# Gathered rows transposed three units further on in each group, and seven groups written out per loop turn

## The chip, the cores and the metric

The kernel runs on one core of a Trainium2 chip. The metric is the device time of one execution in microseconds, the median of repeated runs.

## What is computed

For 64 sequences of 128 tokens: an embedding of rank 16 raised to 1024 channels, a selective state-space layer on its layer norm, and a linear layer with tensorwise fp8 rounding on the next layer norm; both are residual. Cut to what matters:

```python
h = lora_down[input_ids] @ lora_up                       # (64, 128, 1024)
x = layernorm(h)
xp = x @ x_proj_w.T                                      # dt_in (32) | B (16) | C (16)
dt = softplus(dt_in @ dt_proj_w.T + dt_proj_b)
dA, dBx = exp(dt[..., None] * A), dt[..., None] * B * x[..., None]
for t in range(128):                                     # the scan
    state = dA[t] * state + dBx[t]
    y[t] = (state * C[t]).sum(-1)
h = h + y + D * x
out = h + (fp8(layernorm(h)) @ fp8(weight.T)) * scales + bias
```

## The kernel before

There are three stages: `setup_stage` (weights of rank 16), `scan_stage` (embedding, scan and first residual, nearly all of the time) and `ffn_stage` (the fp8 layer). The change touches `scan_stage` alone.

**Groups, units, granules.** The 64 sequences go in 16 groups of 4. A group is 64 units (`UNITS`): 8 blocks of 128 channels, 4 blocks of 4 states, 2 pairs of sequences. Two units are a granule, so a group has 32 granules. For each unit, in this order over the engines:

- ScalarE writes the decays `da` of a granule, four exponentials (`exp_a`, L506), at most four granules ahead of the scan.
- TensorE writes the input of the scan into one of two halves of the PSUM tile `slot` (`trans`, L625, four matmuls that the profile shows as eight). `trans(u)` waits for scan u-2.
- VectorE runs the scan (`scan`, L794) into one of eight places of `hs`.
- GpSimd multiplies a granule by C (`cmul`, L419).
- TensorE turns and sums the result into `yp` (`reduce_n`, L654). In its program `reduce_n(u-6)` stands right behind `trans(u)` (`LAG`), and it waits for GpSimd's granule.

**Jobs between the units.** What the next channels or the next group need is put between units by tables: `PE_Z`, `PE_X`, `PE_U` (matmuls for dt, for x and the transposes of u, for each of the four pairs of channel blocks), `ACT_SP` (`softplus`, L456 to L460, which waits for `z_job`), `DVE_MAX` and `DVE_UX` (dt and u), `ACT_UT`. A key is the unit (PE, DVE) or granule (ACT, POOL) behind which the job stands. The engines take their instructions in the order of the program, so a job that waits holds back all that stands behind it on its engine.

**The gathered rows.** For the next group GpSimd gathers 4 x 128 rows of `lora_down` (`gather`, behind granules 1 and 2), splits them into bf16 parts `est` (`split_job`, behind granule `POOL_SPLIT` = 4, last instruction L380), and TensorE transposes these (`er_job(g+1, 0)`, L684, behind unit `PE_E` = 11). ScalarE copies the result (`et_out`, L477), TensorE makes a product from it (`g_job`, behind unit `PE_G` = 13), VectorE the variance (`variance`, L824 and L827, behind `DVE_VAR` = 13), ScalarE rounds that off (`variance_out`), and GpSimd makes the reciprocal root and the second split (`rstd_job`, behind granule `POOL_RSTD` = 8), which TensorE transposes behind unit `PE_R`. The maxima of the first residual (`h2_far`, L833) stand behind four units of VectorE (`DVE_FAR`).

**The loop.** `groups` (L318) writes the first group and the last by themselves and puts the 14 between them into one loop on each engine:

```python
body(0, False)
with engine.Fori(1, GROUPS - 1) as g:
    body(g, False)
body(GROUPS - 1, True)
```

At the end of a group ScalarE has 64 small activations more (`diagonal`, L526, behind granules 31, 0, 1 and 2), and behind granule 3 it copies `et` (`et_turn`, L496), for which TensorE's first residual of the new group waits (`residual(g, 0)`, L638, at unit 6).

Of the kernel before, what the change touches and what calls it, by code (L numbers as in the profile page):

```python
# [21 lines left out]
GROUPS = BATCH // GB  # L22
# [30 lines left out]
K_GRANULES = GRANULES // KT  # L53

LAG = 6
NDA, NHS = 4, 8
CHAIN = 15


PE_Z = {2: 1, 16: 2, 30: 3, 44: 4}  # L60
PE_X = {6: 1, 20: 2, 34: 3, 48: 4}
PE_U = {8: 1, 22: 2, 36: 3, 50: 4}
PE_E, PE_G, PE_R, PE_C, PE_B = 11, 13, 25, 27, 53
ACT_SP = {2: 1, 9: 2, 16: 3, 23: 4}
ACT_UT = {6: 1, 13: 2, 20: 3, 27: 4}
ACT_ET, ACT_E, ACT_VAR, ACT_R, ACT_C = 3, 7, 9, 14, 15
ACT_Y = {1: 6, 5: 7, 9: 0, 13: 1, 17: 2, 21: 3, 25: 4, 29: 5}
ACT_STATS = {5: 0, 6: 1, 7: 2, 8: 3}
DVE_MAX = {4: 1, 18: 2, 32: 3, 46: 4}
DVE_UX = {6: 1, 20: 2, 34: 3, 48: 4}  # L70
DVE_VAR = 13
DVE_FAR = {9: 0, 10: 1, 11: 2, 12: 3}
POOL_GATHER = {1: (0, 1), 2: (2, 3)}
ACT_B = 29
ACT_DIAG = {31: (0, 1), 0: (2, 3), 1: (4, 5), 2: (6, 7)}
POOL_SPLIT, POOL_RSTD = 4, 8


def static(g, value):
    return isinstance(g, int) and g == value  # L80
# [186 lines left out]
def scan_stage(nc, d, s):  # L267

    with ExitStack() as ctx:
# [48 lines left out]
        def groups(engine, body):  # L318

            body(0, False)  # L320
            with engine.Fori(1, GROUPS - 1) as g:
                body(g, False)
            body(GROUPS - 1, True)

        @block.sync
# [123 lines left out]
        def _(act):  # L449
            def softplus(p):  # L450

                act.wait_ge(z_full, p + 1)
                if not static(p, 0):
                    act.wait_ge(dt_ready, p)
                view = pp[:, :].rearrange("p (j t) -> p j t", j=2)
                nc.scalar.activation(ez[:, :, :], view, ACT.Relu, bias=knee[:, :], scale=-1.0).then_inc(sp_a, 1)  # L456
                act.wait_ge(sp_a, p + 1)
                nc.scalar.activation(ez[:, :, :], ez[:, :, :], ACT.Exp, bias=knee[:, :], scale=-1.0).then_inc(sp_b, 1)
                act.wait_ge(sp_b, p + 1)
                nc.scalar.activation(ez[:, :, :], ez[:, :, :], ACT.Ln, bias=1.0).then_inc(sp_ready, 1)  # L460

            def u_out(p, side):

                act.wait_ge(u_full, p + 1)
                if not (isinstance(p, int) and p < 2):
                    act.wait_ge(v_full, p * PAIR_UNITS - PAIR_UNITS)
                nc.scalar.activation(ut[:, side, :, :], pp[:, :].rearrange("p (r c) -> p r c", r=4), ACT.Copy).then_inc(ut_ready, 1)  # L467
# [12 lines left out]
            def variance_out(ahead):  # L480

                act.wait_ge(vsum_ok, ahead + 1)
                nc.scalar.activation(var[:, 1, :], vsum[:, :], ACT.Relu).then_inc(var_ready, 1)
# [67 lines left out]
            def body(g, last):  # L551
                for gi in range(GRANULES):
# [15 lines left out]
                    if gi == ACT_VAR and not last:  # L568
                        variance_out(g + 1)
                    if gi in ACT_SP and not (last and ACT_SP[gi] == PAIRS):  # L570
                        softplus(g * PAIRS + ACT_SP[gi])
                    if gi in ACT_UT and not (last and ACT_UT[gi] == PAIRS):
                        u_out(g * PAIRS + ACT_UT[gi], ACT_UT[gi] % 2)
                    if last:
# [36 lines left out]
        def _(pe):  # L611
            def trans(g, u):

                k, n, pr = u // K_UNITS, (u // 2) % NQ, u % 2
                if u < K_UNITS:
                    pe.wait_ge(diag_ready, g * K_UNITS + (u + 1))
                if u % PAIR_UNITS == 0:
                    pe.wait_ge(ut_ready, g * PAIRS + (u // PAIR_UNITS + 1))
                if not (static(g, 0) and u < 2):
                    pe.wait_ge(scanned, g * UNITS + (u - 1))  # L620
                for half in range(2):
                    for bp in range(2):
                        rows = slice(HALF * bp, HALF * bp + HALF)
                        to = slot[:, u % 2, bp * GT:(bp + 1) * GT].rearrange("p (n t) -> p n t", n=4)
                        m = nc.tensor.matmul(to[:, :, half * HALF:(half + 1) * HALF],  # L625
                                             ut[rows, (k // 2) % 2, 2 * pr + half, (k % 2) * P:(k % 2 + 1) * P],
                                             diag[rows, 2 * pr + half, 4 * n:4 * n + 4, :], start=True, stop=True)
                m.then_inc(v_full, 1)
# [15 lines left out]
            def reduce_n(g, u):  # L644

                k, pr = u // K_UNITS, u % 2
                if u % K_UNITS == 0:
                    residual(g, k)
                pe.wait_ge(p_ready, g * GRANULES + (u // 2 + 1))
                for bp in range(2):  # L650
                    b = 2 * pr + bp
                    for n in range(4):
                        c = (bp * 4 + n) * SEQ
                        m = nc.tensor.matmul(yp[:, k % 2, b * P:(b + 1) * P], hs[:, u % NHS, c:c + SEQ], ident[:, :],  # L654
                                             start=False, stop=u % K_UNITS == K_UNITS - 1 and n == 3, is_transpose=True,
                                             skip_group_check=True)
                m.then_inc(r_done, 1)

            def z_job(p, q, e):
                for j in range(2):  # L660
                    c = W_Z + (2 * (q % PAIRS) + j) * P
                    m = nc.tensor.matmul(pp[:, j * GT:(j + 1) * GT], wst[:, c:c + P], e[:, 1, :], start=True, stop=True)  # L662
                m.then_inc(z_full, 1)

            def x_job(p, q, e):
                pe.wait_ge(dt_ready, p + 1)
                for j in range(2):
                    c = W_X + (2 * (q % PAIRS) + j) * P
                    m = nc.tensor.matmul(pp[:, j * GT:(j + 1) * GT], wst[0:STACK, c:c + P], e[0:STACK, 1, :], start=True, stop=True)
                m.then_inc(x_full, 1)  # L670

            def u_job(p):
                pe.wait_ge(ux_ready, p + 1)
                for r in range(4):
                    for j in range(2):
                        m = nc.tensor.transpose(pp[:, (2 * r + j) * P:(2 * r + j + 1) * P],  # L676
                                                ux[:, j, r * P:(r + 1) * P], ident[:, :])
                m.then_inc(u_full, 1)
# [30 lines left out]
            def body(g, last):  # L709
                for u in range(UNITS):  # L710
                    trans(g, u)
                    if u >= LAG:
                        reduce_n(g, u - LAG)
                    elif not static(g, 0):
                        reduce_n(g - 1, UNITS + u - LAG)

                    if u in PE_Z and PE_Z[u] == 1:
                        pe.wait_ge(b_ready, g + 1)
                        z_job(g * PAIRS + 1, 1, etn)
                    if u in PE_Z and PE_Z[u] == 2:  # L720
                        if last:
# [3 lines left out]
                        z_job(g * PAIRS + 2, 2, et)  # L725
                    if u in PE_Z and PE_Z[u] == 3:
                        if last:
# [3 lines left out]
                        z_job(g * PAIRS + 3, 3, et)  # L731
                    if u in PE_Z and PE_Z[u] == 4 and not last:
                        pe.wait_ge(ut_ready, g * PAIRS + 4)
                        z_job(g * PAIRS + 4, 4, etn)
                    if u in PE_X and not (last and PE_X[u] == PAIRS):
                        x_job(g * PAIRS + PE_X[u], PE_X[u], etn if PE_X[u] == PAIRS else et)
                    if u in PE_U and not (last and PE_U[u] == PAIRS):
                        u_job(g * PAIRS + PE_U[u])
                    if last:
# [25 lines left out]
            groups(nc.tensor, body)  # L765
            for u in range(UNITS - LAG, UNITS):
                reduce_n(GROUPS - 1, u)

        @block.vector
        def _(dve):  # L770
# [64 lines left out]
            def body(g, last):  # L835
                for u in range(UNITS):
                    scan(g, u)
                    if u in DVE_MAX and not (last and DVE_MAX[u] == PAIRS):
                        dt_max(g * PAIRS + DVE_MAX[u], DVE_MAX[u] % 2)
                    if u in DVE_UX and not (last and DVE_UX[u] == PAIRS):  # L840
                        u_mul(g * PAIRS + DVE_UX[u], DVE_UX[u] % 2)
                    if u in DVE_FAR and not static(g, 0):
                        h2_far(g - 1, DVE_FAR[u])
                    if last:
                        continue
                    if u == DVE_VAR:
                        variance(g + 1)
# [335 lines left out]
```

## Time and profile before

| | us |
|---|---|
| median of 3 runs | 3061.76 (3060.26 to 3064.26) |
| the profiled execution | 3059.68 |
| its span in the profile | 3057.9 |
| scan stage, first scan to last maxima | 89.8 to 2723 |
| fp8 stage | 2723 to the end |

Engines in the rows below: PE is TensorE (matmuls), PEld its weight loads, DVE VectorE, ACT ScalarE, POOL GpSimd. A row of the timeline gives the start and the length of a run of like instructions, and in brackets the idle time of the engine ahead of it with what ended it. `x2` behind a row means that two instructions are merged. Where two follow each other without a gap, the second starts a little ahead of the profiled end of the first: a scan takes 2.27 us in the profile, and scans that follow each other start 2.19 us apart.

### The profile page before, as it was taken

The numbers are of one execution on the slowest core, as the hardware profiler recorded it, in microseconds if no ns is written. First come the engines' busy times: TensorE is split into PE (matmuls) and PEld (weight loads), VectorE is DVE, ScalarE is ACT, GpSimd is POOL, SyncE is SP. The second block draws the span as 40 slices with busy tenths as digits, with TensorE's granted clock in tenths as the row PEclk, the third lists the DMA queues.
The fourth block names the chain that finished last, engine by engine and source line by source line (L and its number), as shares of the span: only waits on it lengthen the run. The fifth ranks groups of instructions, "written<-read, shape, count | busy, mean of one in ns | idle before, by whom it ended". The sixth has DMA issues, their size and how long they took to land. (4 is left out here: it accounts for less than half of the span.)

```text
span 3057.9 us, 54985 instructions
## 1 busy us (share of the span) xinstructions
PE 2733.7 (89%) x20242; PEld 1911.1 (62%) x20242; DVE 2770.4 (91%) x1662; ACT 2194.6 (72%) x3950; POOL 2618.1 (86%) x923
## 2 busy tenths in 40 slices
PE   2698989899898989898989999898989899949999
PEld 1476767677676667676767666666767676734443
DVE  6799989999999999898989999999989899977776
ACT  3778786878777877878786978777877878634443
POOL 2699989999998989898999999998989898954444
PEclk9999999999999999998999999999989999979999
DMA  4002020202010010202020201010010202026665
GB/s 133 1 2 84 2 85 1 85 1 71 15 57 29 30 55 2 84 2 84 2 84 2 85 1 57 29 56 31 17 69 2 84 2 84 1 83 209 221 220 174
DMA packets 43583, 178.47 MB, mean 58 GB/s; under 512 B 7273, under 2 KB 9073, under 8 KB 35122
## 3 DMA queue, kind: packets, MB, share of 16 engines
q1 hardware_dynamic: 29714, 136.36, 12.2%
q10 hardware_dynamic: 11552, 37.85, 3.9%
q0 software_dynamic: 2048, 0.53, 0.6%
q8 instruction: 187, 3.06, 0.4%
q14 instruction: 82, 0.67, 0.1%
HBM read 106.01 MB, written 67.63 MB: 57 GB/s over the span
## 5 line engine op out<-in xcount | busy, mean ns | idle before, releaser
L419 POOL TENSOR_TENSOR s_hs<-s_hs,cbc 128x2048 f32<-128x2048 f32 x512 | 2306.8, 4546 | 174.5 <-DVE s_hs L794 166.6
L794 DVE TENSOR_TENSOR_SCAN s_hs<-da,slot 128x1024 f32<-128x1024 f32 x1024 | 2256.6, 2265 | 134.3 <-PE slot L625 117.8
L506 ACT ACTIVATE da<-dtt,s_aneg 128x508 f32<-128x508 f32 x2048 | 1286.3, 706 | 117.2 <-DVE s_hs L794 117.2
L625 PE MATMUL slot<-diag,u_tok 64*128 64x256 f32 x8192 | 1197.7, 412 | 107.8 <-DVE s_hs L794 72.5
L654 PE MATMUL yp<-s_ident,s_hs 128*128 128x128 f32 x8192 | 1136.3, 283 | 5.7 <-POOL s_hs L419 4.6
L654 PEld LDWEIGHTS yp<-s_ident,s_hs 128*128 128x128 f32 x8192 | 898.9, 143 | 313.5 <-issue 256.6
L625 PEld LDWEIGHTS slot<-diag,u_tok 64*128 64x128 f32 x8192 | 726.2, 191 | 386.5 <-DVE s_hs L794 201.8
L945 POOL TENSOR_TENSOR w<-v,m 128x1024 f32<-128x1024 f32 x64 | 150.5, 2351 | 181.1 <-DVE m L1092 181.1
L456 ACT ACTIVATE ez<-pp,knee 128x1024 f32<-128x1024 f32 x64 | 71.3, 1114 | 265.0 <-PE pp L662 265.0
L526 ACT ACTIVATE diag<-id,bmat 128x64 f32<-128x64 f32 x1024 | 250.3, 334 | 0.0
L1020 PE MATMUL acc<-s_wq,qt 128*128 128x512 bf16 x1024 | 243.7, 381 | 0.0
L965 ACT ACTIVATE qt<-qp 128x1024 bf16<-128x1024 bf16 x64 | 65.5, 1024 | 136.5 <-PE qp L1011 136.5
L1020 PEld LDWEIGHTS acc<-s_wq,qt 128*128 128x128 bf16 x1024 | 92.5, 98 | 106.3 <-issue 16.3
L1104 DVE SCALAR_TENSOR_TENSOR o<-acc,cm,h_in 128x1024 f32<-128x1024 f32 x64 | 82.2, 1284 | 75.0 <-PE acc L1026 75.0
L684 PE MATMUL pp<-identb,est 128*96 128x128 bf16 x128 | 17.0, 272 | 124.9 <-POOL est L380 124.9
L833 DVE TENSOR_REDUCE s_far<-junk 128x1024 f32 (+1 forms) x64 | 77.2, 1207 | 34.6 <-ACT junk L548 34.0
L477 ACT ACTIVATE et_next<-pp 96x512 bf16<-96x512 bf16 x32 | 19.0, 593 | 124.1 <-PE pp L684 124.1
L467 ACT ACTIVATE u_tok<-pp 128x1024 f32<-128x1024 f32 x64 | 65.3, 1020 | 59.1 <-PE pp L676 59.1
L974 ACT ACTIVATE v<-h_in,nb,sc 128x1024 f32<-128x1024 f32 x64 | 79.4, 1241 | 37.2 <-issue 27.7
L684 PEld LDWEIGHTS pp<-identb,est 128*96 128x96 bf16 x128 | 12.8, 158 | 128.5 <-POOL est L380 105.0
L535 ACT ACTIVATE h2o<-yp 128x512 f32<-128x512 f32 x128 | 73.6, 575 | 24.7 <-PE yp L654 24.7
L803 DVE TENSOR_TENSOR dtt<-pp,ez 128x1024 f32<-128x1024 f32 x64 | 76.8, 1200 | 8.9 <-ACT ez L460 8.9
(153 smaller groups left out, 1477.3 us busy)
## 6 DMA issues: line engine op xcount, KB each, us to landing
cbc<-c_scratch SPq DMA_DIRECT2D x64, 1024.0 KB, 4.9
h_scratch<-h2o SPq DMA_DIRECT2D x16, 2048.0 KB, 7.6
h_in<-h_scratch ACTq DMA_DIRECT2D x64, 512.0 KB, 4.5
out_h<-o SPq DMA_DIRECT2D x64, 512.0 KB, 4.3
s_hs<-in_ffn_wT ACTq DMA_DIRECT2D x8, 512.0 KB, 10.7
s_eraw<-in_lora_down,s_idcur POOLq DMA_INDIRECT x64, 3.6
s_wst<-part SPq DMA_DIRECT2D x6, 129.5 KB
c_scratch<-ct SPq DMA_DIRECT2D x16, 32.0 KB, 1.6
```

The costliest lines, as they stand in the source:

```text
L419: nc.gpsimd.tensor_tensor(h, h, cbc[:, 4 * n:4 * n + 4, :].rearrange("p n (b t) -> p b n t", b=GB), ALU.mult).then_inc(p_ready, 1)
L506: m = nc.scalar.activation(da[:, gi % NDA, :, i, 1:SEQ], dtt[:, (k // 2) % 2, k % 2, :].rearrange("p (b t) -> p b t", b=GB)[:, :, 1:SEQ], ...
L526: m = nc.scalar.activation(diag[:, r, n, :], id2[:, :], ACT.Copy, scale=bmat[:, r, n:n + 1])
L625: m = nc.tensor.matmul(to[:, :, half * HALF:(half + 1) * HALF], ut[rows, (k // 2) % 2, 2 * pr + half, (k % 2) * P:(k % 2 + 1) * P], diag[r ...
L654: m = nc.tensor.matmul(yp[:, k % 2, b * P:(b + 1) * P], hs[:, u % NHS, c:c + SEQ], ident[:, :], start=False, stop=u % K_UNITS == K_UNITS - ...
L794: nc.vector.tensor_tensor_scan(hs[:, u % NHS, :], da[:, (u // 2) % NDA, 2 * (u % 2):2 * (u % 2) + 2, :, :].rearrange("p b n t -> p (b n t) ...
L803: nc.vector.tensor_tensor(dtt[:, side, :, :], pp[:, :].rearrange("p (j t) -> p j t", j=2), ez[:, :, :], ALU.max).then_inc(dt_ready, 1)
L833: nc.vector.tensor_reduce(s["far"][:, bass.ds(at, 1)], junk[:, b % 2, :], AX.X, ALU.max).then_inc(far_done, 1)
L945: nc.gpsimd.tensor_tensor(w[:, j % 2, :], v[:, j % 2, :], m[:, j % 2, :], ALU.add).then_inc(w_ready, 1)
L974: nc.scalar.activation(v[:, j % 2, :], h2[:, j, :], ACT.Identity, bias=nb[:, bass.ds(i * UN + j, 1)], scale=sc[:, bass.ds(i * UN + j, 1)]) ...
L1020: nc.tensor.matmul(acc[:, j % 2, n * HD:(n + 1) * HD], qt[:, j % 2, k, :], wq[:, k, n * HD:(n + 1) * HD], start=k == 0, stop=False)
L1104: nc.vector.scalar_tensor_tensor(o[:, j % OP, :], acc[:, j % 2, :], cm[:, 3:4], h2[:, j, :], ALU.mult, ALU.add).then_inc(o_ready, 1)
```

## The change

Three things are done. The loop on each engine runs 2 turns and holds 7 groups a turn. `er_job(g+1, 0)` goes from behind unit 11 to behind unit 14, and all that depends on it goes along: `g_job` and the variance by 3 units, the rest of the chain by 1 to 3 units or one granule, the jobs of the channel pairs 2 to 4 by 1 to 3 units as well. `split_job`, the gathers, the jobs of pair 1 and the diagonals stay where they are.

```diff
+TURN = 7
-PE_Z = {2: 1, 16: 2, 30: 3, 44: 4}
-PE_X = {6: 1, 20: 2, 34: 3, 48: 4}
-PE_U = {8: 1, 22: 2, 36: 3, 50: 4}
-PE_E, PE_G, PE_R, PE_C, PE_B = 11, 13, 25, 27, 53
-ACT_SP = {2: 1, 9: 2, 16: 3, 23: 4}
-ACT_UT = {6: 1, 13: 2, 20: 3, 27: 4}
-ACT_ET, ACT_E, ACT_VAR, ACT_R, ACT_C = 3, 7, 9, 14, 15
+PE_Z = {2: 1, 19: 2, 33: 3, 45: 4}
+PE_X = {6: 1, 23: 2, 37: 3, 49: 4}
+PE_U = {8: 1, 25: 2, 39: 3, 51: 4}
+PE_E, PE_G, PE_R, PE_C, PE_B = 14, 16, 28, 30, 54
+ACT_SP = {2: 1, 10: 2, 17: 3, 23: 4}
+ACT_UT = {6: 1, 14: 2, 21: 3, 27: 4}
+ACT_ET, ACT_E, ACT_VAR, ACT_R, ACT_C = 3, 8, 10, 15, 16
-DVE_MAX = {4: 1, 18: 2, 32: 3, 46: 4}
-DVE_UX = {6: 1, 20: 2, 34: 3, 48: 4}
-DVE_VAR = 13
-DVE_FAR = {9: 0, 10: 1, 11: 2, 12: 3}
+DVE_MAX = {4: 1, 21: 2, 35: 3, 47: 4}
+DVE_UX = {6: 1, 23: 2, 37: 3, 49: 4}
+DVE_VAR = 16
+DVE_FAR = {10: 0, 11: 1, 12: 2, 13: 3}
-POOL_SPLIT, POOL_RSTD = 4, 8
+POOL_SPLIT, POOL_RSTD = 4, 9
...
             body(0, False)
-            with engine.Fori(1, GROUPS - 1) as g:
-                body(g, False)
+            with engine.Fori(0, (GROUPS - 2) // TURN) as i:
+                for j in range(TURN):
+                    body(i * TURN + (j + 1), False)
             body(GROUPS - 1, True)
```

On TensorE, around the transposes of the gathered rows, the program of a group has before (from `trans(11)` on; the rows with `est` are `er_job`):

```order
L625 MATMUL slot<-diag,u_tok 128x4x64 [waits scanned]
L625 MATMUL slot<-diag,u_tok 128x4x64 x3
L654 MATMUL yp<-s_ident,s_hs 128x128 [waits p_ready]
L654 MATMUL yp<-s_ident,s_hs 128x128 x7
L684 MATMUL pp<-identb,est 96x128 [waits est_ready,ut_ready]
L684 MATMUL pp<-identb,est 96x128 x3
L625 MATMUL slot<-diag,u_tok 128x4x64 [waits scanned]
L625 MATMUL slot<-diag,u_tok 128x4x64 x3
```

and now (from the end of the residual of unit 14 on; the lines are three further down in the file):

```order
L643 MATMUL yp<-s_wst,et 128x128
L657 MATMUL yp<-s_ident,s_hs 128x128 [waits p_ready]
L657 MATMUL yp<-s_ident,s_hs 128x128 x7
L687 MATMUL pp<-identb,est 96x128 [waits est_ready,ut_ready]
L687 MATMUL pp<-identb,est 96x128 x3
L628 MATMUL slot<-diag,u_tok 128x4x64 [waits scanned]
L628 MATMUL slot<-diag,u_tok 128x4x64 x3
```

The wait for `est_ready` now stands behind `trans(14)` and the reduction of unit 8, where it stood behind `trans(11)` and that of unit 5.

On ScalarE, around the softplus of pair 2, the program has before (from `exp_a(9)` on):

```order
L506 ACTIVATE da<-dtt,s_aneg 128x4x127 [waits scanned]
L506 ACTIVATE da<-dtt,s_aneg 128x4x127 x3
L535 ACTIVATE h2o<-yp 128x4x128 [waits r_done]
L483 ACTIVATE var<-vsum 128x4 [waits vsum_ok]
L456 ACTIVATE ez<-pp,knee 128x1024 [waits dt_ready,z_full]
L458 ACTIVATE ez<-ez,knee 128x1024 [waits sp_a]
L460 ACTIVATE ez<-ez 128x1024 [waits sp_b]
L506 ACTIVATE da<-dtt,s_aneg 128x4x127 [waits scanned]
```

and now (the first row is `exp_a(10)`):

```order
L509 ACTIVATE da<-dtt,s_aneg 128x4x127 [waits scanned]
L509 ACTIVATE da<-dtt,s_aneg 128x4x127 x3
L486 ACTIVATE var<-vsum 128x4 [waits vsum_ok]
L459 ACTIVATE ez<-pp,knee 128x1024 [waits dt_ready,z_full]
L461 ACTIVATE ez<-ez,knee 128x1024 [waits sp_a]
L463 ACTIVATE ez<-ez 128x1024 [waits sp_b]
L509 ACTIVATE da<-dtt,s_aneg 128x4x127 [waits scanned]
```

Softplus has moved by one granule, two units, while the `z_job` on TensorE that it waits for (`z_full`) has moved by three units, from behind unit 16 to behind unit 19.

## Rows read from the trace of the kernel before

**Rows 1.** The page: busy time of each engine.
```profile
PE 2733.7 (89%) x20242; PEld 1911.1 (62%) x20242; DVE 2770.4 (91%) x1662; ACT 2194.6 (72%) x3950; POOL 2618.1 (86%) x923
```

**Rows 2.** Waits, 260 to 2560 us: who waited for whom, total, times, longest.
```profile
DVE s_hs L794 <- PE slot L625: 115.1, 46, 4.6
DVE s_far L833 <- ACT junk L548: 17.6, 14, 1.3
...
POOL s_hs L419 <- DVE s_hs L794: 110.9, 41, 5.1
```

**Rows 3.** Timeline of DVE, second and fifteenth group: the variance behind unit 13.
```profile
294.25 0.20 DVE L824 TENSOR_TENSOR eg<-pp,s_eraw 128x64 f32<-128x64 f32 x1
...
2431.47 0.20 DVE L824 TENSOR_TENSOR eg<-pp,s_eraw 128x64 f32<-128x64 f32 x1
```

**Rows 4.** Timeline of DVE, third group, behind a turn of the loop.
```profile
413.26 2.29 DVE L794 TENSOR_TENSOR_SCAN s_hs<-da,slot 128x1024 f32<-128x1024 f32 x1 [2.45 <-PE slot L625]
416.86 4.46 DVE L794 TENSOR_TENSOR_SCAN s_hs<-da,slot 128x1024 f32<-128x1024 f32 x2 [1.30 <-PE slot L625]
...
451.54 2.29 DVE L794 TENSOR_TENSOR_SCAN s_hs<-da,slot 128x1024 f32<-128x1024 f32 x1 [4.45 <-PE slot L625]
455.08 1.22 DVE L833 TENSOR_REDUCE s_far<-junk 128x1024 f32 x1 [1.25 <-ACT junk L548]
...
470.93 4.46 DVE L794 TENSOR_TENSOR_SCAN s_hs<-da,slot 128x1024 f32<-128x1024 f32 x2
```

**Rows 5.** Timeline of PE, third group.
```profile
412.00 1.14 PE L625 MATMUL slot<-diag,u_tok 64*128 64x256 f32 x8 [3.01 <-issue]
...
440.34 1.09 PE L654 MATMUL yp<-s_ident,s_hs 128*128 128x128 f32 x8
448.82 0.66 PE L684 MATMUL pp<-identb,est 128*96 128x128 bf16 x4 [7.39 <-POOL est L380]
```

**Rows 6.** Timeline of POOL, third group: granule 6, then granule 9 and on.
```profile
458.57 4.52 POOL L419 TENSOR_TENSOR s_hs<-s_hs,cbc 128x2048 f32<-128x2048 f32 x1 [5.12 <-DVE s_hs L794]
...
477.54 103.40 POOL L419 TENSOR_TENSOR s_hs<-s_hs,cbc 128x2048 f32<-128x2048 f32 x23 [0.16 <-POOL est L380]
```

**Rows 7.** Windows of PE, third group: length, busy, granted clock, DMA share, GB/s.
```profile
449.00:452.00 3.00, 3.00 (x15) 0.50 0.00 0
```

**Rows 8.** Waits of DVE, 249 to 280 us: into the second group, no turn.
```profile
DVE s_hs L794 <- PE slot L625: 1.4, 2, 0.7
DVE ux L814 <- PE pp L669: 1.4, 1, 1.4
DVE dtt L803 <- ACT ez L460: 0.8, 1, 0.8
```

**Rows 9.** Waits of DVE, 2548 to 2580 us: into the last group, no turn.
```profile
DVE s_hs L794 <- PE slot L625: 1.1, 2, 0.6
DVE ux L814 <- PE pp L669: 0.7, 1, 0.7
DVE dtt L803 <- ACT ez L460: 0.7, 1, 0.7
```

**Rows 10.** Timeline of PE, second group: the first residual.
```profile
264.25 0.29 PE L638 MATMUL yp<-s_wst,et 96*128 96x128 bf16 x1 [2.84 <-ACT et L496]
```

**Rows 11.** Timeline of DVE, second group, units 12 and 13.
```profile
287.38 2.29 DVE L794 TENSOR_TENSOR_SCAN s_hs<-da,slot 128x1024 f32<-128x1024 f32 x1 [2.30 <-PE slot L625]
290.93 1.22 DVE L833 TENSOR_REDUCE s_far<-junk 128x1024 f32 x1 [1.26 <-ACT junk L548]
```

**Rows 12.** Timeline of ACT, third group: softplus of pair 2, exponentials behind it.
```profile
463.87 1.11 ACT L456 ACTIVATE ez<-pp,knee 128x1024 f32<-128x1024 f32 x1 [4.76 <-PE pp L662]
...
467.16 9.85 ACT L506 ACTIVATE da<-dtt,s_aneg 128x508 f32<-128x508 f32 x16
```

**Rows 13.** Timeline of DVE, first group: unit 12.
```profile
126.80 2.29 DVE L794 TENSOR_TENSOR_SCAN s_hs<-da,slot 128x1024 f32<-128x1024 f32 x1 [7.99 <-issue]
```

**Rows 14.** Timeline of POOL, first group: granule 6.
```profile
132.85 4.52 POOL L419 TENSOR_TENSOR s_hs<-s_hs,cbc 128x2048 f32<-128x2048 f32 x1 [4.33 <-DVE s_hs L794]
```

More of the change, by code:

```diff
@@ L55 @@
 LAG = 6
+TURN = 7
+assert (GROUPS - 2) % TURN == 0
 NDA, NHS = 4, 8
 CHAIN = 15
-PE_Z = {2: 1, 16: 2, 30: 3, 44: 4}
-PE_X = {6: 1, 20: 2, 34: 3, 48: 4}
-PE_U = {8: 1, 22: 2, 36: 3, 50: 4}
-PE_E, PE_G, PE_R, PE_C, PE_B = 11, 13, 25, 27, 53
-ACT_SP = {2: 1, 9: 2, 16: 3, 23: 4}
-ACT_UT = {6: 1, 13: 2, 20: 3, 27: 4}
-ACT_ET, ACT_E, ACT_VAR, ACT_R, ACT_C = 3, 7, 9, 14, 15
+PE_Z = {2: 1, 19: 2, 33: 3, 45: 4}
[5 more added lines that the diff above has]
+ACT_ET, ACT_E, ACT_VAR, ACT_R, ACT_C = 3, 8, 10, 15, 16
 ACT_Y = {1: 6, 5: 7, 9: 0, 13: 1, 17: 2, 21: 3, 25: 4, 29: 5}
 ACT_STATS = {5: 0, 6: 1, 7: 2, 8: 3}
-DVE_MAX = {4: 1, 18: 2, 32: 3, 46: 4}
-DVE_UX = {6: 1, 20: 2, 34: 3, 48: 4}
-DVE_VAR = 13
-DVE_FAR = {9: 0, 10: 1, 11: 2, 12: 3}
+DVE_MAX = {4: 1, 21: 2, 35: 3, 47: 4}
+DVE_UX = {6: 1, 23: 2, 37: 3, 49: 4}
+DVE_VAR = 16
+DVE_FAR = {10: 0, 11: 1, 12: 2, 13: 3}
 POOL_GATHER = {1: (0, 1), 2: (2, 3)}
```

## The prediction

> **What bounds the kernel now.** I read the page first: three engines are busy for 86% to 91% of the span, VectorE most [rows 1]. With three so near to the limit, busy shares don't say who is waited for, so the waits came next, over the 14 groups of the loop. VectorE stands idle there for 115.1 us ahead of scans, whose input is late, and for 17.6 us ahead of maxima: 132.7 us in 14 groups, 9.5 us a group. GpSimd waits for scans for 110.9 us, 7.9 us a group [rows 2]. The variance stands at 294.25 in the second group and at 2431.47 in the fifteenth [rows 3]: 13 periods, so a group takes 164.4 us. VectorE's own work in it is 164.4 - 9.5 = 154.9 us, GpSimd's 164.4 - 7.9 = 156.5 us. Whatever the schedule does, a group can't fall below 156.5 us: GpSimd is the floor, 7.9 us down.
>
> The timeline of VectorE in one group shows where its waits lie [rows 4]. There are two places. Behind the turn of the loop it waits 2.45 us for unit 0 and 1.30 us for unit 1. Then next to nothing until unit 12, which is 4.45 us late, and 1.25 us more at the last maximum. From there to the end of the group it has no gap.
>
> TensorE shows why [rows 5]. It ends the reduction of unit 5 at 440.34 + 1.09 = 441.4 and then stands at `er_job` for 7.39 us, until GpSimd's split releases it at 448.8. `trans(12)` is queued behind it, VectorE runs out of input, and a little later GpSimd runs out of scans: 5.12 us ahead of granule 6 [rows 6]. Behind the stall the same matmuls run at a granted clock of 0.50, the lower of TensorE's two levels, 1.2 GHz [rows 7]. At the turn TensorE is idle for 3.01 us, marked "issue", that is, it waits for nothing that the profile shows [rows 5].
>
> **Part 1: `er_job` three units later.** `split_job` doesn't move, so what counts is when TensorE gets there. Before, unit 11 started at 451.54 - 4.45 - 1.22 - 2.27 = 443.6 [rows 4], with the maxima behind units 9 and 10 ahead of it; now one of the two (1.2 us) stands later, so it starts at 442.4, unit 12 at 442.4 + 2.2 + 1.2 = 445.8, and that ends at 448.0. `trans(14)` waits for that, takes 1.1 us, then come the residual of 0.5 us and the reduction of 1.0 us: TensorE reaches `er_job` at 450.6. The split has been done since 448.8, so nothing waits, with 1.8 us to spare, and `trans(15)` is out at 452.4 for a scan that starts then. Before, unit 14 started at 458.9 (unit 19 at 470.93, five scans and one job of 1.1 us back), with the variance of 0.45 us ahead of it, that now comes later; the gain is 458.9 - 452.4 - 0.45 = 6.0 us, or simply both waits of the place, 4.45 + 1.25 = 5.7 us. The stretch at half clock goes too; it is not counted again.
>
> What is late next? GpSimd: its granule 6 now starts at about 453.5, straight behind granule 5, so its backlog is about 5 us at most. `reduce_n` needs granule (u-6)/2 only behind `trans(u)`, and I followed this through the second job of GpSimd. A granule takes 103.40/23 = 4.50 us, so granule 8 ended at about 472.4 and the job took the 5.1 us to 477.54 [rows 6]; it now stands behind granule 9; granules 10 to 12 are then at most 0.8 us late for TensorE, which VectorE doesn't feel, as `trans` is up to a unit ahead of it. Cost: 0.
>
> **Part 2: the jobs of pairs 2 to 4.** They are the same instructions at other units, so their busy time is the same. What changes is room. ScalarE waits in `softplus` for `z_job`, and the next exponentials are queued behind it. Before, z ends at about 463.8, softplus starts at 463.87, the first exponentials behind it are done at 467.16 + 9.85/4 = 469.6 [rows 12], and unit 20, which reads them, starts at 470.93 + 2.19 = 473.1 [rows 4]: room 3.5 us. Now z stands behind unit 19 and the exponentials behind softplus belong to unit 22: three units apart and not four, so the room is 3.5 - 2.2 = 1.3 us. The same holds for pair 3 (33 and 36) and pair 4 (45 and 48). Room above zero costs nothing; it is the thinnest place of the new order, and a rival below. The second transposes, now behind unit 28, come at least 5 us behind their split. The other moves (`h2_far`, the copies of u, B and C) keep their distance to within 0.5 us.
>
> **Part 3: seven groups a turn.** 13 turns back become one (the loop is entered and left as before). What is a group boundary worth without a turn? The trace has two: into the second group and into the last. There VectorE waits too: 1.4 + 1.4 + 0.8 = 3.6 us, and 1.1 + 0.7 + 0.7 = 2.5 us [rows 8, 9]. The cause is another one: ScalarE with its 64 diagonal activations; TensorE's first residual waits 2.84 us for the copy of `et` [rows 10]. At a turn this runs beside the turn's own wait. So the turn costs 2.45 + 1.30 = 3.75 us where its absence still costs 3.6 or 2.5: the bounds of this gain are 0.15 and 1.25 us. I take the lower one, since the second group, like the changed ones, has the gathers in it, and the last has not. The code grows sevenfold on each engine. The first and last groups are written out straight already, and the last one runs into its units without any wait but those named, so I take 0 for loading code.
>
> The Trainium skill (Runtime: NRT & Kernel Launch, section on instruction fetch mechanics) says that a taken branch to a place outside the loaded window must fetch its target before the engine can go on, and that straight code is fetched ahead. The 3.01 us of "issue" at the turn agree in kind. By that rule alone each of the 12 turns removed would give back its whole wait, 12 x 3.6 = 43 us more than in the sum below, 2931, which GpSimd's floor cuts to the first rival's 2943. The rows of the boundaries without a turn speak for a small part of it.
>
> **The sum.** The waits of the second group within the 132.7 us are 1.4 [rows 8] + 2.30 + 1.26 [rows 11] = 5.0 us. That leaves 127.7/13 = 9.8 us for each group behind a turn (the third has 9.45). Twelve keep 3.6 of it: 12 x 6.2 = 74.4. The one still behind a turn keeps 3.8: 6.0. The second group loses 2.30 + 1.26 = 3.6. In the first, VectorE waits 7.99 us for unit 12 [rows 13], but GpSimd is behind there and wins only its own 4.33 us [rows 14]: 4.3. The last has no `er_job`: 0. Together 88.3 us. The profiled execution took 3059.7, so 2971.4; the median of the runs lies 2.1 higher, which gives 2973.5, and I say **2974**. The new period of a group would be 154.9 + 3.6 = 158.5 us, above GpSimd's 156.5.
>
> **Rivals.**
> - *The boundary wait goes wholly, GpSimd is the bound.* For it: the rule above, and the last group with 2.5 us only. Against it: ScalarE's diagonals are all still there. 15 groups x 7.9 = 118 us less: 2943. Chance 0.10.
> - *Smaller gain: the softplus chain is late.* TensorE is not always as far ahead as it can be; its work for a unit takes about 2.1 us (1.1 for `trans`, 1.0 for the reduction), and at half clock, as in [rows 7], twice that; so after a stall it can come to z some 2 to 2.5 us late. Then each of three places costs about 1 us: 3 x 1.1 x 15 = 50 us given back, 3023; with one place, 2990. Chance 0.17.
> - *Slower: the same mechanism, further on.* It decides from the point where the three places cost more than the 6.2 us won, so where z is over 1.3 + 6.2/3 = 3.4 us late each time. At 4.5 us late: 3 x 3.2 - 6.2 = 3.4 us more a group, x 15 = 51, 3113. TensorE would have to be bound by itself, and its gaps before `trans` speak against that. Chance 0.03.
> - *The stall only moves along.* If GpSimd reached its split later, as VectorE now goes on without the wait, `er_job` would wait again. But the split's own chain has no wait for VectorE in it behind the boundary. 3055 to 3062. Chance 0.02.
>
> **Chances and range.** The forecast has 0.68, with its own range of 2955 to 2990: the lower end counts 2.5 us instead of 3.6 at boundaries (13 us), the first group in full (5 us); the upper end one late place. The range of 8 in 10 runs from 2950 to 3008, with part of both neighbours. A measurement can tell about 0.2%, 6 us, from no change: faster 0.95, same 0.02, slower 0.03.
>
> **What would show it.** In the new profile TensorE should have no wait of more than 1 us behind L687's `est` from the second group on; VectorE's waits should be about 3.6 us a group, all in units 4 to 9, led by ScalarE; GpSimd's should fall to some 2 us; one turn with 3 us of "issue" on TensorE, at about 1360 us. The variances should stand 158 to 159 us apart. It is wrong if `da` appears among what VectorE waits for (softplus late), or if waits marked "issue" appear inside groups (code loading).

## The result, and the profile after

The changed kernel takes 2954.44 us (median of 4 runs, 2952.11 to 2955.65) where the kernel before takes 3063.01 us: ratio 0.9645, 95% interval 0.9633 to 0.9656. That is 108.6 us less; 88.3 us had been forecast. The profiled execution took 2955.37 us with a span of 2953.6, 104.3 us under the span before.

The page, busy time of each engine. The amounts are nearly those of [rows 1]; only the idle time has gone.

```profile
PE 2693.5 (91%) x20242; PEld 1883.9 (64%) x20242; DVE 2767.7 (94%) x1662; ACT 2189.4 (74%) x3950; POOL 2618.9 (89%) x923
```

Who waited for whom from 245 to 2480 us, the 14 groups of the loop (total, times, longest), first of VectorE, then of GpSimd, then of TensorE; [rows 2] has the same before:

```profile
DVE s_hs L797 <- PE slot L628: 17.6, 27, 3.2
DVE dtt L806 <- ACT ez L463: 10.8, 14, 0.8
DVE ux L817 <- PE pp L672: 7.1, 8, 1.4
DVE s_far L836 <- ACT junk L551: 5.7, 6, 1.0
...
POOL s_hs L422 <- DVE s_hs L797: 15.9, 27, 3.7
...
PE slot L628 <- DVE s_hs L797: 83.4, 143, 2.8
PE yp L641 <- ACT et L499: 39.6, 14, 2.8
PE yp L657 <- POOL s_hs L422: 3.4, 14, 0.8
```

Up to 2450 us, where the last of the 14 groups ends, VectorE's waits come to 39.4 us and GpSimd's to 11.8 us: they fell from 9.5 to 2.8 us a group and from 7.9 to 0.8 us. (With the first 30 us of the last group, which the lists above take in, it would be 3.0 and 1.1 us.) TensorE waits for the scans (L797) and for ScalarE's copy of `et`, and no longer for `est`: that row is gone from the list. The variance of the second and of the fifteenth group, in the place of [rows 3]:

```profile
292.92 0.20 DVE L827 TENSOR_TENSOR eg<-pp,s_eraw 128x64 f32<-128x64 f32 x1
...
2335.57 0.20 DVE L827 TENSOR_TENSOR eg<-pp,s_eraw 128x64 f32<-128x64 f32 x1
```

That makes (2335.57 - 292.92)/13 = 157.1 us a group, from 164.4. The timeline of VectorE shows the two kinds of boundary that are left, without a turn (third group) and with the one turn (ninth group):

```profile
414.67 1.23 DVE L806 TENSOR_TENSOR dtt<-pp,ez 128x1024 f32<-128x1024 f32 x1 [0.78 <-ACT ez L463]
420.74 1.29 DVE L817 TENSOR_TENSOR ux<-pp,dtt 128x512 f32<-128x512 f32 x2 [0.48 <-PE pp L672]
422.71 4.46 DVE L797 TENSOR_TENSOR_SCAN s_hs<-da,slot 128x1024 f32<-128x1024 f32 x2 [0.68 <-PE slot L628]
427.76 4.46 DVE L797 TENSOR_TENSOR_SCAN s_hs<-da,slot 128x1024 f32<-128x1024 f32 x2 [0.58 <-PE slot L628]
...
1346.95 2.29 DVE L797 TENSOR_TENSOR_SCAN s_hs<-da,slot 128x1024 f32<-128x1024 f32 x1 [3.19 <-PE slot L628]
1350.87 4.47 DVE L797 TENSOR_TENSOR_SCAN s_hs<-da,slot 128x1024 f32<-128x1024 f32 x2 [1.62 <-PE slot L628]
```

The first kind costs VectorE 2.5 us here (2.0 to 3.6 over the groups), the second 4.8 us and some small change. The group behind the turn takes 159.3 us, the twelve other periods from the second group to the fifteenth 156.2 to 158.8 us.

### The profile page after: what moved, and what is told of

It is laid out like the page before. It is cut to its first block and busy times, and to the rows that moved or that the text cites. A ratio compares the mean times of both kernels' runs of the same rounds, so it can differ in the third digit from the quotient of the medians.

```text
span 2953.6 us, 54709 instructions
## 1 busy us (share of the span) xinstructions
PE 2693.5 (91%) x20242; PEld 1883.9 (64%) x20242; DVE 2767.7 (94%) x1662; ACT 2189.4 (74%) x3950; POOL 2618.9 (89%) x923
## 5 line engine op out<-in xcount | busy, mean ns | idle before, releaser
L797 DVE TENSOR_TENSOR_SCAN s_hs<-da,slot 128x1024 f32<-128x1024 f32 x1024 | 2255.8, 2264 | 32.6 <-PE slot L628 24.2
L628 PE MATMUL slot<-diag,u_tok 64*128 64x256 f32 x8192 | 1175.4, 406 | 111.7 <-DVE s_hs L797 104.8
L657 PE MATMUL yp<-s_ident,s_hs 128*128 128x128 f32 x8192 | 1119.1, 280 | 13.5 <-POOL s_hs L422 12.6
L657 PEld LDWEIGHTS yp<-s_ident,s_hs 128*128 128x128 f32 x8192 | 884.7, 142 | 313.7 <-issue 252.1
L628 PEld LDWEIGHTS slot<-diag,u_tok 64*128 64x128 f32 x8192 | 713.3, 188 | 386.5 <-DVE s_hs L797 228.4
L968 ACT ACTIVATE qt<-qp 128x1024 bf16<-128x1024 bf16 x64 | 65.6, 1024 | 137.2 <-PE qp L1014 137.2
L641 PE MATMUL yp<-s_wst,et 96*128 96x128 bf16 x512 | 74.0, 225 | 39.6 <-ACT et L499 39.6
L641 PEld LDWEIGHTS yp<-s_wst,et 96*128 96x128 bf16 x512 | 47.7, 99 | 83.3 <-issue 79.1
L836 DVE TENSOR_REDUCE s_far<-junk 128x1024 f32 (+1 forms) x64 | 76.6, 1197 | 20.3 <-ACT junk L551 20.3
L817 DVE TENSOR_TENSOR ux<-pp,dtt 128x512 f32<-128x512 f32 x128 | 80.9, 673 | 7.1 <-PE pp L672 7.1
```

Of the source, the lines that this page charges most:

```text
L641: nc.tensor.matmul(to, et[0:STACK, 0, b * P:(b + 1) * P], wst[0:STACK, W_H + k * P:W_H + (k + 1) * P], start=b == 0, stop=False, skip_grou ...
L797: nc.vector.tensor_tensor_scan(hs[:, u % NHS, :], da[:, (u // 2) % NDA, 2 * (u % 2):2 * (u % 2) + 2, :, :].rearrange("p b n t -> p (b n t) ...
L817: m = nc.vector.tensor_tensor(ux[:, :, :].rearrange("p j (r h b t) -> p (j r) h b t", r=2, h=2, b=2)[:, :, :, bp, :], pp[:, :].rearrange(t ...
```

## The experiments

Theory A is the prediction's: VectorE is the bound, a period is its work plus its waits, and a turn of the loop is worth little. Theory B came from the profile after: GpSimd is as much the bound, and what counts is how long it waits. Unless said otherwise a kernel ran 4 times beside 7 runs of the kernel before.

### The new tables alone

The loop is written as before, one group a turn.

```diff
-            with engine.Fori(0, (GROUPS - 2) // TURN) as i:
-                for j in range(TURN):
-                    body(i * TURN + (j + 1), False)
+            with engine.Fori(1, GROUPS - 1) as g:
+                body(g, False)
```

> The new tables with the loop of before, one group a turn. Theory A (the prediction: VectorE is the bound, a period is its work plus its own waits, so a turn is worth 0.2 us): 13 x 6.0 + 3.6 + 4.3 = 86 us less than before, ratio 0.972. Theory B (GpSimd is the bound at 156 us a group; what counts is how long GpSimd waits, and a turn makes it wait about 2.5 us more than a boundary without one, as the one turn left in the changed kernel shows, 159.4 against 157.0 us): about 72 us less, ratio 0.9765, 18 us above what A gives for it, and groups 159.4 us apart.

Measured: 2974.92 us, ratio 0.9728 (0.9707 to 0.9749), 86.4 us less. That is A's number to within the interval, and B's is just outside. But the four runs lie between 2961.93 and 2984.21, 22 us apart where those of the other kernels lie within 2 to 8 us, and the profiled one was the fastest. Its turns come in two kinds, as TensorE's timeline shows for two of them:

```profile
403.75 1.13 PE L627 MATMUL slot<-diag,u_tok 64*128 64x256 f32 x8 [2.56 <-DVE s_hs L796]
404.81 1.09 PE L656 MATMUL yp<-s_ident,s_hs 128*128 128x128 f32 x8
405.84 1.14 PE L627 MATMUL slot<-diag,u_tok 64*128 64x256 f32 x8
...
1503.64 1.13 PE L627 MATMUL slot<-diag,u_tok 64*128 64x256 f32 x8 [2.96 <-issue]
1504.70 1.80 PE L656 MATMUL yp<-s_ident,s_hs 128*128 128x128 f32 x8
1506.43 2.06 PE L627 MATMUL slot<-diag,u_tok 64*128 64x256 f32 x8
```

and the windows behind them (length, busy, granted clock, DMA share, GB/s):

```profile
404.50:407.50 3.00, 3.00 (x25) 1.00 0.73 298
1504.50:1507.50 3.00, 3.00 (x18) 0.57 0.92 289
```

In the first, TensorE was idle for 2.56 us at the turn and went on at the full clock of 2.4 GHz; in the second it was idle for 2.96 us and fell to near the lower level, 1.2 GHz, for about 3 us. Groups behind the first kind take 156.4 to 157.3 us (157.0 on average), those behind the second 158.4 to 159.0 us. Four of the 13 turns here are of the second kind. By A's sum each would take 154.9 + 3.75 = 158.65 us, while the turns of the first kind stay 1.6 us below that: how near the median comes to A depends on how many turns were of the second kind, and in part that is luck.

### One more execution of it

The same kernel again, one execution with its profile.

> A second look at the new tables with one group a turn, whose runs were 22 us apart (2961.9 to 2984.2) where other kernels repeat within 5. Theory C: what varies is whether TensorE's clock falls behind the turn's wait of 2.5 to 3 us; where it holds, the periods are 157.0 us, where it falls 158.6 us. Then an execution of more than 2970 us has more periods of 158.6 us and more than the first look had (four), about (time - 2955)/1.7 of them, and no other kind of wait.

Measured: 2974.89 us. Of the 13 periods that hold a turn, without the first, which holds the start, 10 are over 158 us (158.4 to 160.1) and three are 157.1, 157.2 and 157.6; the first profile had four over 158. The granted clock over the 3 us from the turn on is 0.50 to 0.75 behind eleven turns, that of the 157.6 us among them, and 1.00 behind the two others; in the first profile it fell behind four. The time alone had given (2974.9 - 2955)/1.7 = 11.7, by the sum in the expectation. The waits are the same by kind, and GpSimd's total is 30.5 us where the first profile had 20.3. The 13 periods sum to 2060.9 us, and to 2047.8 in the first profile: that is the whole difference of 13 us, and seven falls more at 158.8 - 157.0 = 1.8 us each are some 12 of it. So the spread of this kernel is in the main the number of turns behind which TensorE's clock falls, so far as these two profiles show.

### Seven groups a turn alone

```diff
-            with engine.Fori(1, GROUPS - 1) as g:
-                body(g, False)
+            with engine.Fori(0, (GROUPS - 2) // TURN) as i:
+                for j in range(TURN):
+                    body(i * TURN + (j + 1), False)
```

> The tables of before, seven groups a turn. By VectorE's waits (A): 9.8 us in a group behind a turn, 7.1 us in the second group, so 12 x 2.7 = 32 us less, ratio 0.9895. By GpSimd's waits (B): the 2.5 us ahead of its first granule go, the 5.1 us ahead of granule 6 stay: 12 x 2.5 = 30 us less, ratio 0.990. Both say about the same; a ratio of 0.998 or more would mean that the turn is worth 0.2 us here as well.

Measured: 3028.86 us, ratio 0.9896 (0.9879 to 0.9912), 32 us less. The periods are 161.7 us, 2.5 us shorter each, and 165.0 us behind the one turn. With the old tables too the loop has a value far above the 0.2 us that the prediction gave it. TensorE still waits 84.1 us for `est` in 14 places, and GpSimd's waits fell from 7.9 to 5.5 us in each group without a turn, which is B's 2.5 us.

### The other way to take the wait away

```diff
-POOL_SPLIT, POOL_RSTD = 4, 8
+POOL_SPLIT, POOL_RSTD = 3, 8
```

> Before with the split one granule earlier on GpSimd (behind granule 3), nothing else: the other way to take away the same wait. TensorE should wait 7.4 - 4.5 = 2.9 us for est, and scan 12 should not be late any more. If the wait for the split is the cause of the 5.1 us that GpSimd stands idle, this gives as much as the new tables alone, ratio 0.975 to 0.978. If the gain of the new tables comes from the moves of the jobs of pairs 2 to 4, this gives nothing.

Measured: 3001.07 us, ratio 0.9807 (0.9791 to 0.9824), 60 us less, a little short of the expected 0.975 to 0.978. TensorE's and GpSimd's waits (their lists, 245 to 2480 us):

```profile
PE pp L684 <- POOL est L380: 41.3, 14, 3.2
...
POOL s_hs L419 <- DVE s_hs L794: 49.6, 43, 2.7
```

Each of the 14 stalls is 3.0 us in place of 7.4 and GpSimd's waits fell by 4.4 us a group; the period is 160.1 us, 4 us shorter. No job of pairs 2 to 4 was moved, so the stall for the split is the cause of most that the new tables give. The new tables give 26 us more; they also remove the 3 us that remain here, and what else is in that difference no run shows apart.

### Fewer and more turns

`TURN = 2` (six turns back) and `TURN = 14` (none), nothing else.

> The changed kernel with two groups a turn: six turns back and not one. A: 5 x 0.2 = 1 us more than the changed kernel, at most 5 x 1.25 = 6 us. B: 5 x 2.5 = 12.5 us more, 2967 us, ratio 0.9686.

> The changed kernel with all 14 groups in one turn: the one turn back that was left goes. In the changed kernel the two periods around it took 159.3 us where the others took 157.0. Theory B (a turn costs what the fall of TensorE's clock behind it costs, about 2.3 us): 2 to 3 us less than the changed kernel, 2952, which the runs can hardly tell from it. Theory A (0.2 us): no change. Loading twice as much straight code is expected to cost nothing in both; over 2960 would speak against that.

Measured: 2957.95 us, ratio 0.9666 (0.9650 to 0.9682), for two groups a turn; 2949.78 us, ratio 0.9630 (0.9613 to 0.9646), for fourteen. Five turns more cost 3.5 us, 0.7 us each, within A's bounds and far from B's 2.5. But it is an average over two things, which VectorE and GpSimd show the other way about. With two groups a turn, the turns lie ahead of groups 4, 6, 8, 10, 12 and 14. From variance to variance on VectorE, the periods with a turn are 157.3 us and then 156.2 to 157.0; those without are 156.2 us, then 157.6 to 157.9, and 159.1 for the last. On GpSimd, the copies behind the first granules of groups 4, 5 and 6 are

```profile
571.51 0.19 POOL L363 COPY s_idcur<-s_idx 128x4 uint32 x1
...
727.71 0.24 POOL L363 COPY s_idcur<-s_idx 128x4 uint32 x1
...
885.58 0.18 POOL L363 COPY s_idcur<-s_idx 128x4 uint32 x1
```

that is 156.2 us without a turn and 157.9 with one; the later groups alternate in the same way, 156.2 or 156.3 against 157.7 to 158.7. So GpSimd loses 1.3 to 2.1 us in waits at a turn, near B's 2.5, but next to nothing at the boundary that follows (0 to 0.2 us, 1.5 at the last), and two groups together take 314.0 to 315.9 us where they take 313.4 with no turn at all. TensorE is idle for 1.7 to 2.0 us at five of the six turns, and its clock holds behind them; it falls behind the first, at 2.16 us. At the boundaries without a turn TensorE waits 2.84 us for `et`: behind the first its clock held (156.2 us), behind the next five it fell for 3 to 4 us (157.6 to 157.9), behind the last for some 6 us (159.1). The one turn of the changed kernel, behind which it did fall, was worth 4.7 us. A turn thus has no one price. Twice as much straight code costs nothing that shows.

### The room behind softplus

```diff
-PE_Z = {2: 1, 19: 2, 33: 3, 45: 4}
+PE_Z = {2: 1, 20: 2, 33: 3, 45: 4}
```

> The changed kernel with the dt matmul of pair 2 behind unit 20 in place of 19, softplus where it is: one unit of 2.2 us less room ahead of unit 22. By the prediction's working the room is 1.3 us, so now -0.9 us: VectorE should wait about 0.9 us for da (or for ez) in each group and the time should rise by about 14 us to 2968 under A; under B, with GpSimd the bound and VectorE some 1 us ahead, by 0 to 10 us. If no wait for da or ez shows at unit 21 or 22, the room was reckoned too small.

Measured: 2967.18 us, ratio 0.9684 (0.9668 to 0.9700), 12.7 us more than the changed kernel. VectorE's waits have a new row at the top:

```profile
DVE s_hs L797 <- ACT da L509: 14.7, 14, 1.1
```

It is 1.05 us a group at unit 22, so one unit (2.2 us) later ate the room and 1.05 us more: the room was 1.15 us where the prediction reckoned 1.3. The cost came through nearly whole, as A says.

### Who holds the period now

The maxima of the first residual over 64 of their 1024 columns:

```diff
-nc.vector.tensor_reduce(s["far"][:, bass.ds(at, 1)], junk[:, b % 2, :], AX.X, ALU.max)
+nc.vector.tensor_reduce(s["far"][:, bass.ds(at, 1)], junk[:, b % 2, 0:64], AX.X, ALU.max)
```

> The changed kernel with the four maxima of the first residual in a group taken over 64 of 1024 columns only (the bound on the layer norm's extremes is then taken from fewer values): VectorE has 4 x 1.0 = 4 us less work a group. Theory A (VectorE is the bound): 16 x 4 = 64 us less, 2890. Theory B (GpSimd is the bound, waiting 1.1 us a group): at most 15 x 1.1 = 17 us less, 2938 to 2954.

The gathers of the loop left out, so that every group computes with the rows of the first:

```diff
-                pool.wait_ge(gathered, ahead * (16 * GB) + 16 * GB)
+                pool.wait_ge(gathered, 16 * GB)
...
-                    for b in POOL_GATHER.get(gi, ()):
-                        gather(b)
```

> The changed kernel without the gathers of the loop (every group uses the rows of the first group): GpSimd has 5 us less work a group, 151 us. Theory B (GpSimd is the bound): its 156 us no longer hold, but VectorE's own 154.1 us and its waits for ScalarE at the boundary (about 2 us) come next, so the periods go from 157.1 to about 156.1, 15 us less, 2940, and GpSimd's waits rise to 5 us a group. Theory A (VectorE): its waits stay at 3 us, no change, 2954.

And both edits together:

> Both reliefs: no gathers in the loop, and the four maxima over 64 columns. If GpSimd and VectorE are held near one another, each relief alone gives little and both together give much: VectorE then has 150.1 us of work and about 3 us of waits, GpSimd 151 us, so groups of 152 to 153 us, 15 x 4.5 = 68 us less than the changed kernel, 2887. If a third engine (TensorE or ScalarE) is as near, the gain of both is under 30 us, 2925 or more.

Measured: 2946.42 us (ratio 0.9615, 0.9599 to 0.9631) for the maxima, 2949.34 us (0.9627, 0.9611 to 0.9643) for the gathers, 2930.31 us (0.9567, 0.9551 to 0.9583) for both: 8.0, 5.1 and 24.1 us less than the changed kernel. Four microseconds of work taken from VectorE in each group give 0.5 us. A, as an account with one bound, falls. B says this of VectorE rightly, but taking 5 us from GpSimd gives 5.1/15 = 0.3 us. Both together give 24.1/15 = 1.6 us, under the 30 us that the expectation had set as the sign of a third engine. The waits show where it went, VectorE's with the small maxima, GpSimd's without the gathers, VectorE's with both (245 to 2450 us):

```profile
DVE s_far L836 <- ACT junk L551: 39.0, 20, 2.4
```

```profile
POOL s_hs L422 <- DVE s_hs L795: 73.9, 74, 2.7
```

```profile
DVE s_far L834 <- ACT junk L549: 30.8, 15, 2.4
DVE s_hs L795 <- PE slot L626: 20.6, 32, 3.2
DVE ux L815 <- PE pp L670: 11.5, 13, 1.4
DVE dtt L804 <- ACT ez L461: 10.8, 14, 0.8
```

A relieved VectorE waits for ScalarE's squares (L551), a relieved GpSimd waits 5.3 us a group for VectorE, and with both the time is 155.5 us a group (157.9 at the turn), and the longest of VectorE's waits is for ScalarE: for its squares behind granules 5 to 8, and for its softplus and `et` at the boundary. As these runs read, three engines stand within 2 us of one another; ScalarE itself was not relieved in any of them.

### The copy of `et` one granule earlier, and all of it

```diff
-ACT_ET, ACT_E, ACT_VAR, ACT_R, ACT_C = 3, 8, 10, 15, 16
+ACT_ET, ACT_E, ACT_VAR, ACT_R, ACT_C = 2, 8, 10, 15, 16
```

> The changed kernel with the copy of et behind granule 2 on ScalarE, ahead of the diagonals of that granule, and not behind granule 3. Expected of every theory: TensorE's wait of 2.84 us for et at unit 6 goes, and the fall of its clock in about half the groups; softplus of pair 1 comes 1 us later. Theory A (VectorE is the bound): its waits fall from 3.0 to about 1.8 us a group, 14 x 1.2 = 17 us less, 2938. Theory B (GpSimd, which waits only 1.1 us a group, is the bound): at most 14 x 1.1 = 15 us, more likely 5 us, 2949.

Measured: 2946.89 us, ratio 0.9618 (0.9602 to 0.9634), 7.5 us less. TensorE's wait for `et` is gone from its list, and with it the late matmuls behind; what is left of VectorE's waits at the boundary is softplus, 1.73 us a group:

```profile
DVE dtt L806 <- ACT ez L463: 22.5, 13, 1.7
```

GpSimd's waits fell from 11.8 to 4.9 us up to 2450 us. Together with `TURN = 14`:

> All 14 groups in one turn and the copy of et behind granule 2: the two small gains together. If they add, 4.7 + 7.5 = 12 us less than the changed kernel, 2942. GpSimd's floor of 156.0 us a group allows 1.1 us x 14 + 3 = 18 us at most, 2936.

Measured: 2940.90 us, ratio 0.9600 (0.9584 to 0.9616), 13.5 us less than the changed kernel: the two gains add. GpSimd's waits for a scan are down to one up to 2450 us:

```profile
POOL s_hs L422 <- DVE s_hs L797: 1.3, 1, 1.3
```

The groups take 156.0 us on average, GpSimd's own work, which was the floor of the prediction (156.5).

## Why the prediction came out as it did

**Part 1, `er_job`, held.** The stall of 7.39 us behind `est` is gone. In the fifth group `er_job` runs as the row

```profile
753.14 0.39 PE L687 MATMUL pp<-identb,est 128*96 128x128 bf16 x4
```

says: no wait in brackets, and the clock full (0.39 us where the four took 0.66 us in [rows 5]). The new tables alone gave 86.4 us by the medians; the prediction's own terms for that experiment made 86, in part by luck, as said there. The split one granule earlier, which moves nothing else, gave 60 us, so the stall is the cause of most of it. One detail was wrong: GpSimd's backlog behind its second job was reckoned at 0.8 us late for TensorE. That is so from the second group on (longest 0.8), but in the first group, which the prediction had named as held by GpSimd, TensorE waits

```profile
156.28 1.97 PE L657 MATMUL yp<-s_ident,s_hs 128*128 128x128 f32 x8 [3.71 <-POOL s_hs L422]
```

so the first group won 2.5 us (from the first softplus wait of the next group, 260.89 and 257.88, less 0.5 of an earlier start) where 4.3 were put down.

**Part 2, the moved jobs, held.** No wait for `da` shows in the loop; the room was 1.15 us against 1.3 reckoned. The rival of a late softplus did not come.

**Part 3, the loop, is the term that was mis-sized.** It was bounded by 0.15 and 1.25 us a turn and taken at the lower end, 2 us for all. On top of the new tables it gave 20.5 us by the medians (2974.92 to 2954.44; the former is the kernel with the wide spread, whose fastest run is only 7.5 us above the latter), on the old tables 32 us. Two things were missed. First, the wait at a turn was compared with the waits at a boundary without one on VectorE only. Before the change GpSimd is idle 2.45 us at a turn and comes without a wait through a boundary where VectorE loses its time at units 4 to 9, since it is then behind with its gathers. VectorE's 3.6 us there were largely hidden; the prediction read them as paid, although it had put GpSimd's own work at 156.5 us, only 2.0 us under its new period. Part of this stood in its own rows: the second group, behind no turn, also lost 5.70 - 3.56 = 2.1 us less at unit 12 [rows 4, 11]. Second, with the new tables the price of any boundary, with a turn or without, hangs on TensorE's clock behind it. In the changed kernel the clock holds at six of the twelve boundaries without a turn: VectorE waits 2.0 to 2.3 us there, and the periods are 156.2 to 156.5 us. Behind three it is at the lower level for about 3 us: 2.5 to 2.7 us of waits, 156.7 to 157.1 us. Behind the other three it is there for about 6 us: 3.6 to 4.2 us of waits, 157.9 to 158.8 us. The prediction took its 3.6 us from one boundary of the kernel before, and it is one of the last kind; the window behind the wait of [rows 10] reads

```profile
264.25:267.25 3.00, 3.00 (x18) 0.50 0.05 3
```

So it took for every boundary a price that six of the twelve don't pay. With the old tables this makes no difference: with seven groups a turn and the old tables the periods are 161.7 to 161.8 us where the clock holds behind the wait for `et` (1.00) and where it falls (0.50), and what the loop gave there belongs to the first point. With the new tables a turn behind which the clock holds costs 0.7 us more than a boundary behind which it holds (157.0 against 156.3 us).

**The page's rule.** The Trainium skill (Runtime: NRT & Kernel Launch, instruction fetch mechanics) was weighed for its saying that a branch to a place not loaded stalls. TensorE's idle time at the turn agrees in kind (1.7 to 3.4 us over these runs); that it is a fetch no run shows. The rule would have made the sum 43 us better than the forecast; 20 us better was measured, so it pointed the right way and gave about twice too much. And the idle time is not the price of a turn: with a turn in every group and the clock held a group takes 157.0 us, 0.7 us more than without one, and a further 1.6 to 1.8 us come where the clock falls.

**The sum.** New period forecast 158.5 us, measured 157.1. VectorE's waits were 2.8 us and not 3.6, and its own work was put at 154.9 us where 157.1 - 2.8 = 154.3 is measured: from the period of 164.4 us, taken over 13 periods, 9.5 us of waits were subtracted, while the same 13 periods hold 9.8 us each, the figure that the prediction's own sum uses. Between the two profiled executions the gain is 104.3 us where 88.3 had been added up. The 14 groups of the loop, from softplus wait to softplus wait, gave 99.3 us in place of 74.4 + 6.0 + 3.6 = 84.0; the first group 2.5 in place of 4.3; the last, forecast at 0, became 2.2 us shorter, 1.0 of it a wait for the last maximum; and 0.5 us came ahead of the first scan. The other 3.5 us of the 19.6 between 2974 and 2954.4 lie between profiled executions and medians.

Some of the signs that the prediction named came out otherwise. VectorE's list is led by TensorE's `slot` (17.6 us) and not by ScalarE, though most of that goes with TensorE's own wait for ScalarE's `et`: without it VectorE waits 2.3 us for `slot` in place of 17.1 up to 2450 us. GpSimd's waits are 0.8 us a group and not some 2. TensorE's idle time at the one turn is 2.81 us, put down to a scan and not to "issue". The variances stand 157.1 us apart and not 158 to 159.

## What to carry to other kernels

When two engines are within 2% of each other, add up the waits of both: a wait that you mean to remove is worth what the slower of the two loses by it, and one that only the other has is already paid. Adding a wait in this kernel cost nearly its full length (12.7 us of 14.7 above) while removing work from one engine gave next to nothing (0.5 us of 4). A job that waits for another engine belongs behind the work that can be done without it; count its room in units at the pace of the bound, which was good to 0.15 us here. If runs of one kernel lie far apart while others repeat, look for a wait on TensorE that comes back in every turn (1.6 to 3 us here): its clock may fall or hold behind it. And before the waits of one boundary are taken as the price of all, see what the clock did behind it.

## What was not expected of the hardware

TensorE's clock takes either of two ways behind waits of nearly the same length. At the boundaries of the changed kernel TensorE waits 2.84 us for `et` each time, and the windows of 3 us behind two of these waits read

```profile
419.50:422.50 3.00, 3.00 (x12) 0.50 0.18 6
733.00:736.00 3.00, 3.00 (x23) 1.00 0.14 6
```

It is the half clock in some groups and the full one in others; ahead of both TensorE had worked at its full clock. Behind the turns of the new tables alone it fell after 2.45 us of idle time and held after 2.71 us, in one execution; with two groups a turn it held after 1.7 to 2.0 us and fell once after 2.16 us. With the copy of `et` one granule earlier, two groups show the same rows ahead of a wait of the same length, and the clock holds at 1.00 behind the first and falls to 0.50 behind the second:

```profile
1672.32 1.13 PE L628 MATMUL slot<-diag,u_tok 64*128 64x256 f32 x8 [1.58 <-DVE s_hs L797]
...
1828.55 2.08 PE L628 MATMUL slot<-diag,u_tok 64*128 64x256 f32 x8 [1.59 <-DVE s_hs L797]
```

So the length of the wait alone does not decide it, and what does the runs don't show. At the two boundaries above VectorE's waits come to 2.5 us behind the half clock and 2.0 us (0.78 + 0.31 + 0.95) behind the full one. How long the clock stays down counts too: it was about 3 us in the first of these windows, and where it was about 6 us VectorE's waits are 3.6 us and more.
